# Chain copies of a recurrent block moved from VectorE and GpSimd to ScalarE, with new engine orders

### Which function is being tuned?

```python
def _ln(x, w, b):
    m = jnp.mean(x, axis=-1, keepdims=True)
    v = jnp.mean((x - m) ** 2, axis=-1, keepdims=True)
    return (x - m) * jax.lax.rsqrt(v + EPS) * w + b

# B = 32 sequences, L = 128 tokens, E = 512 = H 32 heads x S 16
xn = _ln(x, ln1_w, ln1_b)
sx = _token_shift(xn, state[:, 1])        # previous token minus this one
xxx = jnp.tanh((xn + sx * maa_x) @ maa_w1).reshape(b, l, 5, 1, 32)
xxx = jnp.matmul(xxx, maa_w2).reshape(b, l, 5, E)
x5 = xn[:, :, None] + sx[:, :, None] * (maa_stack + xxx)
w = jnp.exp(-jnp.exp(time_decay + jnp.tanh(x5[:, :, 1] @ decay_w1) @ decay_w2))
r = x5[:, :, 3] @ Wr.T; k = x5[:, :, 0] @ Wk.T; v = x5[:, :, 2] @ Wv.T
g = silu(x5[:, :, 4] @ Wg.T)              # r, k, v, w: heads of 16
def step(s, rkvw):                        # along the 128 tokens
    r_t, k_t, v_t, w_t = rkvw
    a = k_t[:, :, :, None] * v_t[:, :, None, :]
    out = jnp.einsum('bhk,bhkd->bhd', r_t, u * a + s)
    return (a + w_t[:, :, :, None] * s, out)
att = group_norm(scan(step, s0, (r, k, v, w)))
x = x + att * g @ Wo.T
xn2 = _ln(x, ln2_w, ln2_b); sx2 = _token_shift(xn2, state[:, 0])
rr = sigmoid((xn2 + sx2 * ffn_maa_r) @ ffn_Wr.T)
kk = square(relu((xn2 + sx2 * ffn_maa_k) @ ffn_Wk.T))
x = x + rr * (kk @ ffn_Wv.T)
```

### What was edited?

The three copies of each VectorE chain (k into kc4, into kc16, and the last 16 columns into k64) become ScalarE activations (Copy) in stages kleaf and kblock, counted by a new semaphore kput. The two GpSimd multiplications by one (r into rst) become ScalarE activations in stages rleaf and rblock, counted by rput. kchain counts 22 instead of 25 to a sequence and rchain 4 instead of 6. VectorE waits for kput before it overwrites kT in two places, GpSimd waits for rput before it scales r again, SyncE waits for rput alone before it loads rm, and kt0 and kt1 wait for both kchain and kput. All five engine orders are new, as are the orders of the first and last steps and two entries of the table of PSUM banks (not shown here).

```diff
-NK, NR, NBON = 25, 6, 3
+NK, NR, NBON, NKP, NRP = 22, 4, 3, 3, 2
...
-PE_ORDER = ["V7", "kt0", "hs_0", "A0", "kv0", "mixWV", "aT1", "V0", "wv.0", "wv.1", "A1", "vt_1", "V1", "hs_1", "A2", "V2",
- "v.0", "v.1", "A3", "mixKR", "V3", "kt1", "z", "kv1", "k.0", "yT", "k.1", "decay", "A4", "mixG", "aT0", "r.0",
- "xT", "r.1", "V4", "A5", "wo.0", "wo.1", "V5", "A6", "g.0", "x2T", "g.1", "h", "A7", "V6", "vt_0", "kk.0",
- "kk.1", "rr.0", "rr.1"]
-ACT_ORDER = ["kt0", "dec0", "E0", "att1", "E1", "vtm1", "gn_square", "E2", "gn_std", "v", "E3", "kt1", "z", "dec1", "yT",
- "k", "decay", "E4", "xT", "r", "E5", "E6", "x2T", "g", "h", "att0", "E7", "vtm0", "kk", "rr"]
-DVE_ORDER = ["attb1", "hs_0", "kv0", "mixV", "mixW", "gn_sum", "chain1", "wv", "ln1_stats", "hs_1", "gn_var", "chain1b",
- "gn_rec", "chain1c", "mixK", "kv1", "mixR", "attb0", "mixG", "ln1", "chain0", "xT", "wo", "ln2_stats", "ln2",
- "x2T", "g", "chain0b", "xr", "chain0c"]
-POOL_ORDER = ["hs_0", "bon0", "mixV", "gn_sub", "hs_1", "mixW", "rch1", "wv", "rch1b", "bon1", "mixK", "gn_scale",
- "ln1_stats", "mixR", "yT", "mixG", "rch0", "ln2_stats", "rch0b"]
-SP_ORDER = ["x", "S0", "M1", "F1", "M2", "M3", "out", "x2", "S1", "M4", "M5", "F0", "M6", "M7", "M0"]
+PE_ORDER = ["V7", "kt0", "hs_0", "kv0", "A0", "mixWV", "aT1", "V0", "wv.0", "wv.1", "A1", "vt_1", "V1", "hs_1", "A2",
+ "v.0", "v.1", "A3", "mixKR", "V2", "kt1", "V3", "z", "kv1", "k.0", "yT", "k.1", "decay", "A4", "mixG", "aT0",
+ "r.0", "xT", "r.1", "A5", "V4", "wo.0", "wo.1", "g.0", "A6", "V5", "x2T", "g.1", "h", "A7", "V6", "vt_0",
+ "kk.0", "kk.1", "rr.0", "rr.1"]
+ACT_ORDER = ["kt0", "dec0", "E0", "att1", "E1", "vtm1", "rleaf1", "E2", "kleaf1", "gn_square", "gn_std", "kblock1", "v",
+ "rblock1", "E3", "kt1", "z", "yT", "dec1", "k", "decay", "xT", "E4", "r", "E5", "rleaf0", "E6", "x2T", "g",
+ "h", "rblock0", "kleaf0", "att0", "kblock0", "vtm0", "kk", "E7", "rr"]
+DVE_ORDER = ["attb1", "hs_0", "kv0", "mixV", "chain1", "mixW", "wv", "gn_sum", "hs_1", "chain1b", "gn_var", "chain1c",
+ "mixK", "ln1_stats", "mixR", "gn_rec", "kv1", "attb0", "ln1", "mixG", "xT", "chain0", "wo", "ln2_stats", "ln2",
+ "x2T", "g", "xr", "chain0b", "chain0c"]
+POOL_ORDER = ["hs_0", "bon0", "rch1", "mixV", "gn_sub", "hs_1", "rch1b", "wv", "mixW", "mixK", "gn_scale", "mixR", "yT",
+ "bon1", "ln1_stats", "mixG", "ln2_stats", "rch0", "rch0b"]
+SP_ORDER = ["S0", "M1", "M2", "M3", "x", "out", "x2", "F1", "S1", "M4", "M5", "M6", "M7", "M0", "F0"]
...
-                sp.wait_ge(rchain, blk.count(2 * NR, NR * (b + 1)))
+                sp.wait_ge(rput, blk.count(2 * NRP, NRP * (b + 1)))
...
             def r_leaves(blk, b):
 
-                first = 2 * NR, NR * b
                 rb = rT[:, b, :, :]
                 leaf = rb.rearrange("p g (f q) -> p (g f) q", q=4)
                 gp.wait_ge(kchain, blk.count(2 * NK, NK * b + 6))
                 gp.tensor_tensor(leaf[:, :, 2:4], leaf[:, :, 2:4],
                                  t2[:, :].rearrange("p (f q) -> p f q", q=2)[:, :, 0:1]
                                  .broadcast_to([P, G * 32, 2]), ALU.mult).then_inc(rchain, 1)
-                gp.wait_ge(rchain, blk.count(first[0], first[1] + 1))
-                if blk.past(UNITS, 4 * (b + 1) - UNITS):
-                    gp.wait_ge(read_done, blk.count(UNITS, 4 * (b + 1) - UNITS))
-                gp.tensor_tensor(rst[:, b, :, R4C:R64A].rearrange("p g (n t) -> p g n t", t=12),
-                                 rb.rearrange("p g (n t) -> p g n t", t=16)[:, :, :, 4:16],
-                                 one[:, :].unsqueeze(2).unsqueeze(3).broadcast_to([P, G, 8, 12]), ALU.mult)\
-                  .then_inc(rchain, 1)
 
             def r_blocks(blk, b):
 
                 per, base = 2 * NR, NR * b
                 rb = rT[:, b, :, :]
                 sub = rb.rearrange("p g (n l q) -> p (g n) l q", l=4, q=4)
-                gp.wait_ge(kchain, blk.count(2 * NK, NK * b + 13))
+                gp.wait_ge(kchain, blk.count(2 * NK, NK * b + 12))
+                gp.wait_ge(rput, blk.count(2 * NRP, NRP * b + 1))
                 gp.tensor_tensor(sub[:, :, 1:4, :], sub[:, :, 1:4, :],
                                  cu[:, :, 0:3].unsqueeze(3).broadcast_to([P, G * 8, 3, 4]), ALU.mult)\
                   .then_inc(rchain, 1)
-                gp.wait_ge(rchain, blk.count(per, base + 3))
-                gp.tensor_tensor(rst[:, b, :, R16C:R4C].rearrange("p g (n t) -> p g n t", t=48),
-                                 rb.rearrange("p g (n t) -> p g n t", t=64)[:, :, :, 16:64],
-                                 one[:, :].unsqueeze(2).unsqueeze(3).broadcast_to([P, G, 2, 48]), ALU.mult)\
-                  .then_inc(rchain, 1)
-                gp.wait_ge(kchain, blk.count(2 * NK, NK * b + 21))
+                gp.wait_ge(rchain, blk.count(per, base + 2))
+                gp.wait_ge(kchain, blk.count(2 * NK, NK * b + 19))
                 parts = rb.rearrange("p g (c l q) -> p g c l q", c=2, l=4)
                 carryover = du[:, :, :].rearrange("p (g c) l -> p g c l", c=2)
                 for c, col in ((0, R64A), (1, R64B)):
...
                 ve.wait_ge(kchain, turn_(8))
-                ve.tensor_copy(
-                               bass.AP(kc4[b], 0, [[G * 8 * REC4, P], [REC4, n4], [12, 3], [1, 4]]),
-                               kn[:, :, 0:3, :]).then_inc(kchain, 1)
                 ve.tensor_tensor(cu[:, :, 0], t2n[:, :, 0, 0], t2n[:, :, 0, 1], ALU.mult).then_inc(kchain, 1)
                 ve.tensor_tensor(cu[:, :, 1], t4p[:, :, 0], t4p[:, :, 1], ALU.mult).then_inc(kchain, 1)
                 ve.tensor_tensor(rec[:, :, 8:12], kn[:, :, 0, :], t4p[:, :, 1:2].broadcast_to([P, n4, 4]),
                                  ALU.mult).then_inc(kchain, 1)
+                ve.wait_ge(kchain, turn_(10))
+                ve.tensor_tensor(cu[:, :, 2], cu[:, :, 1], t4p[:, :, 2], ALU.mult).then_inc(kchain, 1)
                 ve.wait_ge(kchain, turn_(11))
-                ve.tensor_tensor(cu[:, :, 2], cu[:, :, 1], t4p[:, :, 2], ALU.mult).then_inc(kchain, 1)
-                ve.wait_ge(kchain, turn_(12))
+                ve.wait_ge(kput, blk.count(2 * NKP, NKP * b + 1))
                 ve.tensor_tensor(rec[:, :, 16:24], rec[:, :, 8:16], t4p[:, :, 2:3].broadcast_to([P, n4, 8]),
                                  ALU.mult).then_inc(kchain, 1)
+                ve.wait_ge(kchain, turn_(12))
+                ve.tensor_tensor(cu[:, :, 3], cu[:, :, 2], t4p[:, :, 3], ALU.mult).then_inc(kchain, 1)
                 ve.wait_ge(kchain, turn_(13))
-                ve.tensor_tensor(cu[:, :, 3], cu[:, :, 2], t4p[:, :, 3], ALU.mult).then_inc(kchain, 1)
-                ve.wait_ge(kchain, turn_(14))
                 ve.tensor_tensor(kb.rearrange("p g (n t) -> p (g n) t", t=16)[:, :, 0:12], rec[:, :, 16:28],
                                  t4p[:, :, 3:4].broadcast_to([P, n4, 12]), ALU.mult).then_inc(kchain, 1)
 
             def chain_end(blk, b, turn_, kb, rec16, kc, cuc, n16):
-                ve.wait_ge(kchain, turn_(15))
+                ve.wait_ge(kchain, turn_(14))
                 ve.tensor_tensor(du[:, :, 2], cuc[:, :, 0], cuc[:, :, 1], ALU.mult).then_inc(kchain, 1)
                 ve.wait_ge(kchain, turn_(16))
-                ve.tensor_copy(bass.AP(kc16[b], 0, [[G * 2 * REC16, P], [REC16, n16], [48, 3], [1, 16]]),
-                               kc[:, :, 0:48].rearrange("p n (l t) -> p n l t", t=16)).then_inc(kchain, 1)
-                ve.wait_ge(kchain, turn_(17))
                 ve.tensor_tensor(du[:, :, 3], du[:, :, 2], cuc[:, :, 2], ALU.mult).then_inc(kchain, 1)
                 ve.tensor_tensor(rec16[:, :, 32:48], kc[:, :, 0:16], cuc[:, :, 1:2].broadcast_to([P, n16, 16]),
                                  ALU.mult).then_inc(kchain, 1)
                 ve.tensor_copy(du[:, :, 1], cuc[:, :, 0]).then_inc(kchain, 1)
-                ve.wait_ge(kchain, turn_(20))
+                ve.wait_ge(kchain, turn_(18))
+                ve.wait_ge(kput, blk.count(2 * NKP, NKP * b + 2))
                 ve.tensor_tensor(rec16[:, :, 64:96], rec16[:, :, 32:64],
                                  cuc[:, :, 2:3].broadcast_to([P, n16, 32]), ALU.mult).then_inc(kchain, 1)
                 if blk.past(2, b):
                     ve.wait_ge(decayed, blk.count(2, b))
                 ve.tensor_tensor(du[:, :, 4], du[:, :, 3], cuc[:, :, 3], ALU.mult).then_inc(kchain, 1)
-                ve.wait_ge(kchain, turn_(22))
+                ve.wait_ge(kchain, turn_(20))
                 if blk.past(2, b):
                     ve.wait_ge(kt_done, blk.count(2, b))
                 kt = k64[:, 0:G * 64].rearrange("p (g t) -> p g t", g=G)
@@ -728,7 +716,6 @@
                                  rec16.rearrange("p (g c) t -> p g c t", c=2)[:, :, 0, 64:112],
                                  cuc.rearrange("p (g c) l -> p g c l", c=2)[:, :, 0, 3:4]
                                  .broadcast_to([P, G, 48]), ALU.mult).then_inc(kchain, 1)
```

(69 more changed lines are left out.)

### What does the profiler show before the change?

One profiled execution on the slowest core, in us unless ns is written; L12 is line 12 of the kernel. 1 busy time (PEld: TensorE's weight loads), 2 busy tenths in 40 slices (PEclk: granted clock), 3 DMA queues, 4 the chain that ended last, 5 costly groups with the idle time before them and its releaser, 6 DMA issues.

```text
span 1587.3 us, 52041 instructions
## 1 busy us (share of the span) xinstructions
PE 1477.1 (93%) x22980; PEld 1088.7 (69%) x22980; DVE 960.4 (61%) x1990; ACT 518.7 (33%) x910; POOL 609.2 (38%) x528
## 2 busy tenths in 40 slices
PE   8988999999999899998999999899999999999688
PEld 7866776756777676766766677576776766676464
DVE  3667657665675746567665665756567665654542
ACT  1323433323333333333333343333333333332232
POOL 3343526234261522516244261523526244251421
PEclk9999999999999999999999999999999999999899
DMA  7111111011110201101011110201112021010110
GB/s 288 32 29 41 38 28 59 7 39 52 35 53 7 72 17 38 50 27 55 14 49 42 36 52 16 63 17 39 50 28 59 7 61 29 23 50 8 39 43 27
DMA packets 56449, 68.13 MB, mean 43 GB/s; under 512 B 23264, under 2 KB 40032, under 8 KB 55200
## 3 DMA queue, kind: packets, MB, share of 16 engines
q1 hardware_dynamic: 56224, 64.79, 13.4%
HBM read 43.75 MB, written 8.39 MB: 33 GB/s over the span
## 4 chain that ended last, share of the span: by engine, by line
PE 72%; DVE 23%; issue 2%; ACT 1%; SPq 1%; POOL 1%; DMA 0%; DVEq 0%; ACTq 0%; POOLq 0%
PE pairs L1223 21%; PE pairs L1242 20%; PE pairs L1234 4%; DVE x L778 4%; PE at_ps L1151 3%; PE pairs L1250 3%; PE at_ps L1144 3%; DVE xu L743 2%; DVE kT L685 2%; PE att_ps L1214 2%; DVE cu L692 2%; PE pairs L1332 2%; PE pairs L1287 2%; PE pairs L1305 1%; PE pairs L1266 1%
## 5 line engine op out<-in xcount | busy, mean ns | idle before, releaser
L1223 PE MATMUL pairs<-x,wts 128*128 128x256 f32 x1760 | 398.8, 382 | 0.1
L1223 PEld LDWEIGHTS pairs<-x,wts 128*128 128x128 f32 x1760 | 328.1, 191 | 45.5 <-issue 3.3
L778 DVE SCALAR_TENSOR_TENSOR x<-pairs,vecs,sx 128x256 f32<-128x256 f32 x316 | 129.3, 475 | 144.4 <-PE pairs L1299 122.0
L548 POOL TENSOR_TENSOR x<-x,xnT 128x1024 f32<-128x1024 f32 (+1 forms) x79 | 159.4, 2019 | 115.1 <-DVE x L778 115.1
L974 ACT ACTIVATE at<-at_ps 128x512 f32<-128x512 f32 x128 | 76.1, 594 | 311.9 <-PE at_ps L1151 305.4
L558 POOL TENSOR_TENSOR bonv<-bonv,lag 128x256 f32<-128x256 f32 x32 | 27.0, 844 | 234.5 <-DVE lag L798 234.5
L1223 PE MATMUL pairs<-yT,wts 128*128 128x256 f32 x512 | 115.6, 384 | 0.5 <-DVE gT L809 0.5
L1242 PE MATMUL pairs<-wts,cen 128*128 128x512 f32 x240 | 110.4, 612 | 3.0 <-DVE x L778 2.9
L1151 PE MATMUL at_ps<-rm,kc 128*16 128x128 f32 (+1 forms) x2048 | 112.1, 278 | 0.2 <-issue 0.2
L1242 PE MATMUL pairs<-wts,yT 128*128 128x512 f32 x240 | 108.4, 604 | 0.0
L1223 PEld LDWEIGHTS pairs<-yT,wts 128*128 128x128 f32 x512 | 97.2, 193 | 13.7 <-DVE gT L809 0.7
(11 more groups left out here) (197 smaller groups left out, 2660.0 us busy)
## 6 DMA issues: line engine op xcount, KB each, us to landing
rm<-rst SPq DMA_DIRECT2D x1024, 12.0 KB
xu<-in_x SPq DMA_DIRECT2D x16, 512.0 KB, 3.9
wts<-in_wts SPq DMA_DIRECT2D x8, 1024.0 KB, 14.3
kvs<-in_s SPq DMA_DIRECT2D x32, 256.0 KB, 2.8
s<-in_s SPq DMA_DIRECT2D x32, 256.0 KB
x<-in_x SPq DMA_DIRECT2D x15, 512.0 KB, 4.4
out<-sx SPq DMA_DIRECT2D x15, 512.0 KB, 3.0
prev<-in_prev SPq DMA_DIRECT2D x32, 4.0 KB, 3.9
```

Source lines behind the costliest of these rows:

```text
L548: gp.tensor_tensor(t, t, old, ALU.add).then_inc(x5_ready, 1)
L778: last = ve.scalar_tensor_tensor(seqs(mixed(name, a), g), ps[:, :, g * L:(g + 1) * L], vecs[:, vec, g:g + 1], seqs(sx, g), ALU.add, ALU.mult)
L1223: last = pe.matmul(ps[:, g // 2, TB * (g % 2):TB * (g % 2 + 1)], wts[:, m, k, g * P:(g + 1) * P], source[:, k, :], start=(k == 0), stop=(k ...
```

### How fast was the old version?

| | before |
|---|---|
| median of 3 runs | 1585.97 us (1582.46 to 1586.12) |
| the profiled execution: time, span | 1589.06 us, 1587.3 us |
| granted TensorE clock, mean | 0.973 |
| PE busy | 1477.1 us, 93% |
| PE weight loads busy | 1088.7 us, 69% |
| VectorE (DVE) busy | 960.4 us, 61% |
| GpSimd (POOL) busy | 609.2 us, 38% |
| ScalarE (ACT) busy | 518.7 us, 33% |
| chain that ended last | PE 72%, DVE 23%, issue 2%, ACT 1%, POOL 1% |

### What happened to the run time?

The kernel now needs 3.7% less time.

The kernel after takes 1527.71 us (median of 4, 1524.23 to 1528.01) against 1586.05 us before (4 runs): a ratio of 0.9632, with a 95% interval of 0.9612 to 0.9652, 3.7% faster. That is outside the predicted range, whose lower end was 1543 us.

The account below looks back on a forecast made before the run. TensorE, busy for 93% of the span, bounds the kernel; about 20, few and about 5 us of its waits go and 3 us come back, making 22 us (1.4%). Forecast 1564 us, range 1543 to 1588.

Parts of the forecast that it names:

- The bound: TensorE, busy for 93% of the span, bounds the kernel; only its idle time caused by the chains can be won.
- the sum: TensorE's idle time: about 20, few and about 5 us won at three waits, 3 us back; 22 us, 1.4%.
- 30.6 us at the transposes: TensorE's 14 waits at the transposes of k64 for VectorE's last chain copy; about 20 us should go.
- 12.1 us at the decay's matmul: TensorE's wait at the decay's first matmul for the mixes behind the VectorE chain; few us should go.
- 10.8 us at the read-out: TensorE's wait at the read-out for ScalarE's evictions; about 5 us should go, three read-outs now standing behind the next level.
- 3 us back: New waits of TensorE that the change brings, 3 us, taken off the idle time won.
- The first two terms: Idle time won at the transposes of k64, about 20 of 30.6 us, and decay's first matmul, few of 12.1 us.
- the forecast of the chain: VectorE's chain before each transpose loses at least 1.4 us of copies; GpSimd's moved work takes about 2 to 4 more.
- the stretching: VectorE chain operations take 2.39 us beside a GpSimd operation of 2.36 us; moving GpSimd's work saves about 2 to 4 us.
- The price at ScalarE: Two hops through ScalarE, which is 33% busy, and kput as one more condition of the transposes.
- the rival for a slower time: Copies behind ScalarE's evictions hold both chains: 1 us more in each of 32 chains, nothing won, 1618 us; slower, chance 0.13.

### Why was the prediction wrong: the clock left out, the idle time mis-sized?

**The main cause.** TensorE no longer waits for the second sequence's chain (VectorE's row of products and scaled k) at the transposes of k64. That wait was 30.6 us in 14 steps before and is gone, and with it went the stretches at 1.2 GHz that came with it: TensorE spent 88.1 us at that clock before, 47.8 us of them around these waits, and 32.4 us after. What made the chain late was mostly not its own work: two of its VectorE operations took 2.39 us each instead of 0.41 and 0.21, for as long as a GpSimd addition of 2.2 or 2.4 us ran beside them. Changing only GpSimd's order in the kernel before, so that these additions don't run beside the chain, shortened the chain from 11.8 to 6.5 us, took 18.0 us off PE busy time and brought the kernel to 0.9745 of its time (0.9723 to 0.9767), over two thirds of the whole effect (0.9632), with every copy left where it was.

**The bound was right.** The prediction said that TensorE, busy for 93% of the span, bounds the kernel and that its idle time is what can be won, above all the wait at those transposes. Its 22980 matmuls are unchanged and it is now busy for 95%.

**The step that failed first: the clock was not in the sum.** The prediction counted idle time only, 22 us of it, and put longer or shorter matmuls at nothing. PE busy time fell by 22.9 us of its own, with the same matmuls. The idle time won, 38.6 us, would by itself have made some 1547 us, an estimate from these figures that lies inside the predicted range; with the clock's part it was 1527.71. One wait in the kernel before shows how, first TensorE's rows, then stretches of it (4 us each, columns: busy time and instructions of PE, PEld, DVE, ACT and POOL, granted clock, DMA share, GB/s):

```profile
646.44 0.66 PE L1164 MATMUL kv_ps<-ident,k 128*128 128x128 f32 x4 [2.04 <-DVE k L731]
648.00 1.98 PE L1305 MATMUL pairs<-x,dec 128*64 128x128 f32 x16 [0.91 <-DVE x L778]
```

```profile
644.00:648.00 4.00, 1.05 (x38) 0.65 (x36) 3.95 (x13) 0.85 (x2) 3.04 (x5) 0.98 0.55 186
648.00:652.00 4.00, 4.00 (x52) 3.33 (x53) 1.13 (x2) 2.46 (x6) 3.92 (x5) 0.50 0.07 19
652.00:656.00 4.00, 4.00 (x14) 3.31 (x13) 2.42 (x6) 0.00 (x0) 2.48 (x2) 0.67 0.09 24
656.00:660.00 4.00, 4.00 (x25) 3.57 (x24) 0.00 (x0) 1.93 (x4) 0.91 (x2) 1.00 0.29 72
```

TensorE waits 2.04 us for the chain and 0.91 us for the mix behind it; then it works without a pause at a granted clock of 0.50, which is 1.2 GHz, before 2.4 GHz come back. In 10 of the 14 waits for the chain the clock fell like this, during the wait or within 2.5 us behind it. In the kernel after the same place reads so:

```profile
712.00:716.00 4.00, 4.00 (x78) 3.25 (x76) 2.86 (x8) 1.91 (x5) 2.47 (x3) 1.00 0.23 83
716.00:720.00 4.00, 3.64 (x140) 2.85 (x139) 2.66 (x6) 2.19 (x5) 4.00 (x3) 1.00 0.46 140
```

That such a wait is the cause is shown by putting one back: with 12 small VectorE copies in the chain of the kernel after, TensorE waited 3.7 us in each full step and PE busy time rose by 19.6 us, with the clock at 1.2 GHz during or right behind 13 of 15 waits. Those waits are longer than the ones that the change took away; for the short ones the evidence is the kernel before, and the 18.0 us of PE busy time that went with them when only GpSimd's order was changed. The Trainium skill, "TensorE: Matmul & The Clock Gate", section "What's actually happening", says that the array runs at 2.4 GHz when it has been busy and falls back to 1.2 GHz after idling; the two levels and the fall agree with this trace.

**The second: the idle time won was mis-sized.** The prediction took 20 of the 30.6 us at the transposes, few of the 12.1 us at the decay's matmul and 5 of the 10.8 us at the read-out, and gave 3 us back: 22 us. All 30.6 us went, among them the 7.5 us of the last step, which stayed when only GpSimd's steady order was changed (7.6 us) and went with the new orders of the last step; the decay's matmul lost 8.6 us of its wait, the read-out 7.5 us, and lines that the sum didn't have another 14 us or so. What came back was some 24 us and not 3, the largest part of it 7.4 us at v's matmuls, in 13 waits. In all TensorE's idle time fell by 38.6 us. The first two terms were capped too low, though the forecast of the chain was about right: it gave at least 1.4 us for the copies and 2 to 4 us for the stretching, against typical waits of 1.1 to 2.2 us. The chain became 4.2 us shorter, so by the prediction's own numbers the whole wait had to go in every full step. Once a chain is earlier by more than the wait, the term is the full wait.

**The price at ScalarE was real, and the rival for a slower time did not come.** The prediction said that copies in ScalarE's fixed order could hold both chains; at 1 us more in each of 32 chains it had 1618 us. VectorE did wait for ScalarE's first copy of k:

```profile
DVE kc L688 <- ACT kc L1025: 40.2, 17, 8.8
```

In the full steps this is 2.0 us each, in the first sequence's chain, which ends 9.0 us before TensorE needs it, so it cost nothing there. But ScalarE's order ties more than the chains. With GpSimd's additions put back beside the chain in the kernel after, the chain was 2.5 us longer and still 1.4 us ahead of the transposes of k64; yet ScalarE's last copy of k came late, the eviction of v behind it too, and in 13 steps TensorE waited 1.1 us, at the mix of k and r, for the PSUM bank that this eviction frees. The kernel took 1536.0 us.

**Which part of the change did it.** The new orders alone gave a ratio of 0.9690 (0.9664 to 0.9717), the moved copies alone in the old orders 0.9779 (0.9742 to 0.9815), both 0.9632 (0.9612 to 0.9652). The copies alone took 1.8 us from the chain, about the typical wait, while the stretched operations stayed (up to 2401 ns for 32 columns). Each half removes the same wait, so their gains overlap, and in the new orders the copies add only 0.6%, in idle time alone (PE busy is 1453.8 us without them and 1454.2 with them). How that 0.6% splits over the smaller waits was not isolated. Between the kernel before with only GpSimd's order changed and the kernel after lie 22.5 us of span, 4.9 us of PE busy time and 17.6 us of idle time; the waits that differ most are those of the read-out (14.3 against 3.3 us) and of the last step's transposes (7.6 us against none). How these 22.5 us split over the other engines' orders was not tried.

### What carries over to other kernels?

Where an engine is busy for over 90% and waits a few us in every step, look for the one chain that it waits for, and price the wait twice: the idle time, and the lower clock behind it. Then read the chain's operations one by one: where an operation's maximum is ten times its median, look at what runs beside it on another engine; moving that can be worth more than taking work away. A chain made earlier by more than the wait gives back the whole wait and no more, so two remedies for one wait don't add up. And before work is put into another engine's fixed order, look at what stands behind it there: a late chain holds that up as well.

### What did the runs show of the hardware?

A GpSimd addition holds up VectorE operations for as long as it runs. A VectorE product of 32 columns, 0.21 us by itself, took 2.39 us beside a GpSimd addition of 2.36 us, starting and ending with it to within 0.1 us, and a VectorE copy with a single input was held too (128x8: 0.17 us at the median, up to 2.28 us). The Trainium skill, "SBUF — State Buffer", section "SBUF: two separate sides", describes a port pair that the two share as an exclusive lock held for a whole instruction; for VectorE operations with two inputs the trace agrees. ScalarE's copies of 128x384 took 0.51 to 0.52 us beside GpSimd and VectorE work alike.

The clock's share was larger than the waits let one think: behind waits of 2.04 and 0.91 us close together the granted clock was 0.50 in the next 4 us. It did not fall in all 14 steps with such a wait, but in 10.
